# First attention run over the first 256 keys alone, projection operands taken over in three pieces, and a reordered start

### What does this kernel compute?

```python
phi   = w_phi @ x + b_phi          # 64 x 1024
theta = (w_theta @ x + b_theta).T  # 1024 x 64
g     = (w_g @ x + b_g).T          # 1024 x 64
y     = softmax(theta @ phi, axis=-1) @ g
x1    = w_mask @ y.T + b_mask + x
# second layer
q = w1b @ relu(w1a @ x1 + b1a) + b1b   # 16 x 1024
k = w2b @ relu(w2a @ x1 + b2a) + b2b
out = x1 + x1 @ softmax(q.T @ k, axis=-1).T
```

### What was edited?

The first run, (0, 0), covers key unit 0 alone and (0, 1) covers units 1 to 3. The projections go to three banks (`acc[0]`, `st[1]`, `acc[1]`) in pieces of 256, 256 and 512 pixels, and theta and phi are taken over piece by piece, partly by GpSimd. The first maximum is over 256 keys: `nat` holds 2 x 256 scores of one key unit, reduced in one instruction. `theta_first` is a copy of the first quarter with its own maximum row. The dummies go from 10 to 7, the fold and all of g (three pieces) behind the first spread, and the head of `STEPS` is reordered. The diff, cut to its core:

```diff
-WARM_UP = 10
+WARM_UP = 7
+PIECES = (slice(0, QUART), slice(QUART, HALF), slice(HALF, N))
...
-NAT = [(0, c, h) for q in range(0, CHUNKS, 2) for h in range(2) for c in (q, q + 1)]
+FIRST_UNITS = 2
+NAT = [None] * FIRST_UNITS + [(0, i, 1) for i in range(2)]
+NAT += [(0, c, h) for q in range(2, CHUNKS, 2) for h in range(2) for c in (q, q + 1)]
 NAT += [(1, 2 * (t - QUARTERS) + i, h) for t, h in RUNS_1 for i in range(2)]
 NAT += [(1, 2 * (WHOLE - QUARTERS) + i, 1) for i in range(2)]
 STEPS = [
-    ("st", 0, 0), "nat",
-    ("st", 0, 1), ("negmax", 0, 1), "nat", ("values", 0, 0), "g1", "nat",
-    ("st", 0, 2), "nat", ("combine", 1, 0), ("values", 0, 1),
-    ("st", 0, 3), ("negmax", 1, 0), ("values", 0, 2), "nat",
-    ("st", 1, 0), ("values", 0, 3), "nat",
+    ("st", 0, 0), ("g", 0), "nat", "nat", ("g", 1), ("values", 0, 0), ("negmax", 0, 1), "nat", "nat", ("g", 2),
+    ("st", 0, 1),
+    ("st", 0, 2), "nat", ("values", 0, 1), "nat",
+    ("st", 0, 3), ("values", 0, 2), ("combine", 1, 0), ("negmax", 1, 0), "nat", ("values", 0, 3),
+    ("st", 1, 0), "nat",
...
-NEGMAX = {(0, 0): 0, (0, 1): 1, **{run: n + 2 for run, n in order("combine").items()}}
+NEGMAX = {(0, 1): 0, **{run: n + 1 for run, n in order("combine").items()}}
...
+NAT_RING = banks(*(("nat", n) for n in range(FIRST_UNITS)), *filter(in_nat, STEPS))
+POST_RING = banks(("negmax", 0, 0), ("fold",), *filter(in_post, STEPS))
...
+    if t == 0:
+        return ((t, 0), range(1)) if u == 0 else ((t, 1), range(1, UNITS))
...
+        theta_first = sb("theta_first", [CI + 1, QUART], f32r)
...
+        first_max = sb("first_max", [P, 2, FIRST_UNITS + 1], f32r)
...
+        def proj(p):
+            pixels = PIECES[p].stop - PIECES[p].start
+            return (acc[0].rearrange("p a b -> p (a b)"), st[1], acc[1].rearrange("p a b -> p (a b)"))[p][:, :pixels]
...
+            if (t, h) == (0, 0):
+                return theta_first, slice(0, QUART), MAX_ROW_0
+            return (theta_max, quart(t), MAX_ROW_0) if t < QUARTERS else (q, quart(t), MAX_ROWS_1[h])
...
+            def nat_of_unit(u):
+                ring = NAT_RING["nat", u]
+                take(nat_left[ring], (part_max_ready, u + 1))
+                pe.wait_ge(theta_max_ready, 1)
+                pe.wait_ge(phi_one_ready[u], 1)
+                for i in range(2):
+                    last = mm(nat[ring][:, i * QUART:(i + 1) * QUART], theta_max[:, chunk(i)], phi_one[:, quart(u)],
+                              start=True, stop=True)
+                last.then_inc(nat_ready, 1)
...
+                if (t, h) == (0, 0):
+                    pe.wait_ge(part_max_ready, 1)
+                else:
+                    pe.wait_ge(negmax_ready, NEGMAX[t, h] + 1)
...
+                elif n == 1:
+                    for semaphore, value in projection_left(1):
+                        pe.wait_ge(semaphore, value)
...
             pe.wait_ge(warm_ready, 1)
             for _ in range(WARM_UP):
-                mm(st[0][:, 0:P], warm[:, :], warm[:, :], start=True, stop=True)
+                mm(nat[0][:, 0:P], warm[:, :], warm[:, :], start=True, stop=True)
             pe.wait_ge(first_loaded, 16)
-            for h in range(2):
-                projection(h)
+            projection(0)
+            projection(1)
             pe.wait_ge(rows_ready, 2)
-            fold()
-            nat_scores(0)
-            nat_scores(1)
-            g_values(0)
-            nat_scores(2)
-            nat_scores(3)
+            nat_of_unit(0)
+            projection(2)
             pe.wait_ge(ident_ready, 1)
             spread_negmax(0, 0)
+            nat_of_unit(1)
+            fold()
             pe.wait_ge(ones_ready, 2)
...
             theta_high(0)
+            phi_high(0)
             phi_with_one(1)
+            theta_high(1)
+            place_negmax(0, 0)
             folded()
-            phi_high(0)
-            phi_high(1)
-            g_copied(0)
-            place_negmax(0, 0)
             for name, *of in STEPS:
                 if name in part:
                     part[name](*of)
-                if (name, *of) == ("exp", 0, 0):
-                    theta_high(1)
+                if (name, *of) == ("g_copied", 1):
+                    theta_high(2)
...
+            def maxima_of_unit(u):
+                dve.wait_ge(nat_ready, u + 1)
+                vec.reduce_max(first_max[:, :, u], nat[NAT_RING["nat", u]][:, :].rearrange("p (c k) -> p c k", c=2), AX.X,
+                               negate=True).then_inc(part_max_ready, 1)
...
+            def combine_first():
+                dve.wait_ge(part_max_ready, FIRST_UNITS + 2)
+                vec.tensor_reduce(negmax[:, 0, 1, :], first_max[:, :, :].bitcast(f32), AX.X, ALU.min).then_inc(negmax_ready, 1)
+                dve.wait_ge(negmax_ready, 1)
+                vec.tensor_tensor(own[:, 0, :], negmax[:, 0, 1, :].bitcast(f32), first_max[:, :, 0].bitcast(f32),
+                                  ALU.subtract).then_inc(own_ready, 1)
...
             phi_with_one(0)
-            theta_low(0, HALF)
-            maxima(0)
-            maxima(1)
-            combine(0, 0)
+            theta_low(0)
             phi_low(0)
-            maxima(2)
-            maxima(3)
-            combine(0, 1)
+            maxima_of_unit(0)
+            phi_with_one(2)
+            maxima_of_unit(1)
             phi_low(1)
             for name, *of in STEPS:
                 if name in part:
                     part[name](*of)
-                if (name, *of) == ("exp", 0, 1):
-                    theta_low(HALF, N)
+                if (name, *of) == ("max", FIRST_UNITS + 1):
+                    combine_first()
+                    theta_low(1)
+                    phi_low(2)
+                    theta_low(2)
...
+            def phi_copied(p):
+                pool.wait_ge(phi_one_ready[p], 1)
+                gp.tensor_copy(phi[CI:, PIECES[p]], phi_one[:CI, PIECES[p]]).then_inc(phi_hi_ready[p], 1)
             pool.wait_ge(ident_ready, 1)
-            theta_copied(0, QUART)
-            pool.wait_ge(theta_hi_ready, 1)
             gp.memset(g_val[:, :, P:], 1.0).then_inc(ones_ready, 1)
             gp.memset(v_val[:, :, P:], 1.0).then_inc(ones_ready, 1)
             pool.wait_ge(ones_ready, 2)
-            theta_copied(QUART, HALF)
-            theta_copied(HALF, N)
+            theta_copied(0)
+            pool.wait_ge(theta_hi_ready, 1)
+            gp.tensor_copy(theta_first[:CI, :], theta_max[:CI, PIECES[0]]).then_inc(theta_first_ready, 1)
+            pool.wait_ge(theta_first_ready, 1)
+            phi_copied(1)
+            theta_copied(1)
+            phi_copied(2)
+            theta_copied(2)
```

More of the change, by code:

```diff
@@ L77 @@
     "nat": ["max"], "negmax": ["place"], "st": ["exp"], "values": ["close"], "turn": ["copy_x1"],
-    "g1": ["g1_copied"], "conv": ["hid", "hid_lo"], "k": ["k_hi", "k_lo"], "q": ["q_hi", "q_lo"]}
-count = 4
+    "g": ["g_copied"], "conv": ["hid", "hid_lo"], "k": ["k_hi", "k_lo"], "q": ["q_hi", "q_lo"]}
+count = FIRST_UNITS
 for n, step in enumerate(STEPS):
@@ L105, in in_post @@
 def in_post(step):
-    return step[0] in ("g1", "turn", "conv", "k", "q") or step[0] == "negmax" and not in_nat(step)
-NAT_RING = banks(*(("nat", n) for n in range(4)), *filter(in_nat, STEPS))
-POST_RING = banks(("fold",), ("g0",), ("negmax", 0, 0), *filter(in_post, STEPS))
+    return step[0] in ("g", "turn", "conv", "k", "q") or step[0] == "negmax" and not in_nat(step)
+NAT_RING = banks(*(("nat", n) for n in range(FIRST_UNITS)), *filter(in_nat, STEPS))
+POST_RING = banks(("negmax", 0, 0), ("fold",), *filter(in_post, STEPS))
 def run_of(t, u):
@@ L116, in run_of, with piece_of @@
         return (t, 0), range(UNITS)
+    if t == 0:
+        return ((t, 0), range(1)) if u == 0 else ((t, 1), range(1, UNITS))
     h = u // (UNITS // 2)
     return (t, h), range(h * UNITS // 2, (h + 1) * UNITS // 2)
+def piece_of(t):
+    return min(t, len(PIECES) - 1)
 def attention_program(nc, x, x_turned, first_weights, value_weights, late_weights, out):
@@ L188, in attention_program @@
         theta_hi_ready = sem("theta_hi_ready")
+        theta_first_ready = sem("theta_first_ready")
         theta_lo_ready = sem("theta_lo_ready")
-        phi_one_ready = [sem(f"phi_one_ready{h}") for h in range(2)]
-        phi_hi_ready = sem("phi_hi_ready")
+        phi_one_ready = [sem(f"phi_one_ready{p}") for p in range(len(PIECES))]
+        phi_hi_ready = [sem(f"phi_hi_ready{p}") for p in range(len(PIECES))]
         phi_lo_ready = sem("phi_lo_ready")
@@ L202, in attention_program @@
         negmax_spread = sem("negmax_spread")
-        negmax_placed = {(t, h): sem(f"negmax{t}_{h}_placed") for t, h in NEGMAX}
+        negmax_placed = {(t, h): sem(f"negmax{t}_{h}_placed") for t, h in SPREAD}
         st_ready = sem("st_ready")
@@ L232, in chunk @@
             return slice(c * P, (c + 1) * P)
-        def proj(start, stop):
-            bank = acc[start // HALF].rearrange("p a b -> p (a b)")
```

(143 more changed lines are left out.)

1 line of the change is left out of this document (removed).

### Where does the old version spend its time?

One profiled execution on the slowest core, in us unless ns is written; L12 is line 12 of the kernel. 1 busy time (PEld: TensorE's weight loads), 2 busy tenths in 40 slices (PEclk: granted clock), 3 DMA queues, 4 the chain that ended last, 5 costly groups with the idle time before them and its releaser, 6 DMA issues.

```text
span 70.2 us, 1372 instructions; the slowest of 8 cores (68.6 to 70.2 us)
## 1 busy us (share of the span) xinstructions
PE 65.4 (93%) x480; PEld 61.5 (88%) x480; DVE 42.1 (60%) x101; ACT 40.0 (57%) x84; POOL 6.6 (9%) x15
## 2 busy tenths in 40 slices
PE   3999996999999999999999999998999999999940
PEld 3998874999999999999998998897999999999930
DVE  0000799999459806992279657903976869957050
ACT  0800795866733476844974759389446846646400
POOL 6700220197000000000000000000000000000000
PEclk9999999999999999999999999999999999999999
DMA  0971370000000000000000000000000000022202
GB/s 1 230 95 51 117 294 0 0 0 0 9 0 0 0 0 0 0 0 9 5 5 0 0 0 0 9 0 0 0 0 0 0 0 0 9 75 75 75 0 75
DMA packets 1812, 1.99 MB, mean 28 GB/s; under 512 B 205, under 2 KB 1678, under 8 KB 1806
## 3 DMA queue, kind: packets, MB, share of 16 engines
q1 hardware_dynamic: 1584, 1.77, 9.0%
q10 hardware_dynamic: 222, 0.14, 0.8%
HBM read 1.38 MB, written 0.52 MB: 27 GB/s over the span
## 4 chain that ended last, share of the span: by engine, by line
PE 86%; ACT 7%; DVE 2%; issue 1%
PE acc L399 38%; PE nat L343 10%; PE st L439 7%; PE st L369 6%; PE st L370 5%; PE st L372 5%; PE acc L307 4%; PE post L399 2%; PE post L418 2%; ACT phi L462 2%; PE nat L351 2%; PE post L351 2%; PE post L410 1%; PE post L325 1%; PE post L427 1%; DVE res L656 1%
## 5 line engine op out<-in xcount | busy, mean ns | idle before, releaser
L496 ACT ACTIVATE probs<-st 128x512 f32<-128x512 f32 x32 | 19.1, 596 | 12.9 <-PE st L370 7.4
L591 DVE TENSOR_REDUCE part_max<-nat 128x1 f32<-128x512 f32 x32 | 21.1, 687 | 3.2 <-PE nat L343 2.7
L399 PE MATMUL acc<-g_val,probs 128*128 128x129 f32 x128 | 17.0, 275 | 0.0
L399 PEld LDWEIGHTS acc<-g_val,probs 128*128 128x128 f32 x128 | 16.2, 191 | 0.4
L399 PE MATMUL acc<-v_val,probs 128*128 128x129 f32 x112 | 15.4, 277 | 0.0
L399 PEld LDWEIGHTS acc<-v_val,probs 128*128 128x128 f32 x112 | 14.2, 191 | 0.4
L369 PE MATMUL st<-theta,phi 128*128 128x256 f32 x32 | 8.9, 298 | 0.6 <-ACT theta_max L512 0.6
L370 PE MATMUL st<-theta_max,phi_one 65*128 65x256 f32 x32 | 8.4, 283 | 0.0
L372 PE MATMUL st<-q,k 128*128 128x256 f32 x32 | 7.4, 312 | 0.0
L343 PE MATMUL nat<-phi_one,theta_max 65*128 65x512 f32 x16 | 7.0, 460 | 0.0
L369 PEld LDWEIGHTS st<-theta,phi 128*128 128x128 f32 x32 | 6.1, 190 | 0.9 <-issue 0.9
(11 more groups left out here) (74 smaller groups left out, 79.3 us busy)
## 6 DMA issues: line engine op xcount, KB each, us to landing
x_sb<-x_dram SPq DMA_DIRECT2D x4, 128.0 KB, 3.5
xt<-x_turned_dram SPq DMA_DIRECT2D x1, 512.0 KB, 4.1
out_dram<-res SPq DMA_DIRECT2D x3, 128.0 KB, 1.9
w_late<-late_dram SPq DMA_DIRECT2D x1, 192.0 KB, 4.2
out_dram<-res SPq DMA_DIRECT2D x2, 64.0 KB, 1.7
w_first<-w_dram ACTq DMA_DIRECT2D x1, 68.0 KB, 2.8
w_value<-value_dram ACTq DMA_DIRECT2D x1, 65.0 KB
```

The costliest lines, as they stand in the source:

```text
L399: last = mm(sums_of(n, c), probs[t, u][:, i, chunk(c)], value[:, 2 * u + i, :], start=clears, stop=u == units[-1] and i == 1, skip_group_c ...
L496: run(probs[t, u][:, :, :], st[n % 2][:, :].rearrange("p (m n) -> p m n", m=2), ACT.Exp).then_inc(probs_ready, 1)
L591: vec.reduce_max(part_max[:, layer, c, h:h + 1], nat[NAT_RING["nat", n]][:, :], AX.X, negate=False).then_inc(part_max_ready, 1)
```

### How fast was the old version?

| what | value |
|---|---|
| time, median of 3 (lowest, highest) | 72.06 us (72.0, 79.36) |
| profiled execution: its own time, its span | 72.03 us, 70.2 us |
| spans of the 8 cores | 68.6 to 70.2 us |
| granted TensorE clock, all cores | 1.000 |
| busy PE, DVE, ACT, POOL | 65.4, 42.1, 40.0, 6.6 us |
| share of the chain that ended last: PE, ACT, DVE, issue | 86%, 7%, 2%, 1% |
| PE busy in 10-15, 15-20, 20-25, 50-65 us | 4.36, 5.00, 5.00, 15.00 us |
| DVE busy in 5-10, 10-15 us | 2.50, 4.74 us |

### What was predicted before the run?

The prediction took TensorE as the bound behind the start, so only its losses ahead of about 15 us counted: 1.2 + 1.0 - 0.7 = 1.5 us, from 72.06 to 70.5 us, range 69.6 to 71.9.

### What happened to the run time?

Change in run time: -0.7%.

The changed kernel takes 0.993 of the time before, 95% interval 0.991 to 0.995: 0.5 us gained of 72, where 1.5 us were forecast. The plain median of its 19 runs is 72.83 us, above that of before (71.99 us), because 12 of them (before: 1 of 19) took 72.7 us or more, and the ratio leaves such runs out on both sides.

A forecast was written before the change was run, and what follows sets the result against it.

The forecast's parts named there:

- What bounds the kernel: Behind the start TensorE bounds: busy 5.00 of 5.00 us from 15 us on, its work there unchanged.
- The earlier start: Opening of TensorE: six dummy records fewer, projections start at about 4.3 instead of 5.5 us, 1.2 us gained.
- The idle time: TensorE ahead of about 15 us: about 1.0 us of idling won by reordering, some 0.7 us lost to new waits.
- won: TensorE's idling for placing the maximum (0.64 us) and for folded weights (about 0.4 us): only about 1.0 us recoverable.
- given back: TensorE newly waits for the first theta piece, the first maximum and the folded weights: some 0.7 us together.
- the wait that it feared: Around 10 to 15 us: busy VectorE gets the second maximum late, which may hold run (0, 1); no separate size.
- The first score product: Start of the first score product on TensorE: estimated at 8.7 us instead of 11.74.
- The other side: Early TensorE gaps prolong half speed by some microseconds and VectorE's queue holds the spread of (0, 1): 72.3 us, slower.

### Why was the prediction wrong?

The change was forecast at 1.5 us, as a sum of 1.2 us of earlier start, 1.0 us of idle time won and 0.7 us given back. It brought 0.5 us. The direction was right, the size was not: a third of the gain came. By the ratio (0.993 of 71.99 us) the time is 71.5 us, inside the range of 69.6 to 71.9; the plain median of 72.83 us is outside it, above the kernel before.

**What bounds the kernel: right.** The forecast took TensorE as the bound and its work as unchanged. From the first projection to the second layer's first convolution (where both kernels issue the same list again) TensorE's records take 17.1 us at full speed in both.

**The earlier start: right in size.** 1.2 us were forecast, 1.27 us came: the first projection starts at 4.21 instead of 5.48 us. The landing that the forecast gave for it was a misreading that did no harm: 3.5 us is the median over the four quarters of x, and the first one landed at 3.3 to 3.6 us before (3.3 to 4.1 after), so on most cores the end of the seven dummies, not the data, sets the start. This is the whole gain. With only the dummies cut from 10 to 7, the kernel before falls to 0.992 (0.990 to 0.994) of its time, which is as much as the complete change brings (0.993).

**The idle time: this is the step that failed.** The forecast let the reordering win 0.3 us net (1.0 won, 0.7 given back). In fact it wins nothing. The changed kernel with its 10 dummies put back is slower than before, 1.006 (1.004 to 1.008); and between cores of each that run at full speed from the first projection on, TensorE needs 19.43 us instead of 18.67 to the second layer's first convolution, 0.76 us more. The term "won" was right: 1.0 us was forecast, and on core 0 the 0.82 us for placing the first maximum by ScalarE and the 0.33 us for the folded weights are gone, 1.15 us. The term "given back" was mis-sized: 0.7 us was forecast, 1.8 us came. The new waits on core 0 are 0.32 us for the first takeovers, 0.56 us for the first maximum, 0.38 us for a bank that VectorE still has to reduce and 0.23 us for an exponential, and the smaller steps add up to about 0.7 us instead of 0.4. The forecast had named the first two, and one for the folded weights that did not come; the wait that it feared, VectorE holding the spread of the second maximum, cost 0.16 us, and the bank and the exponential stand nowhere in it. With the half-speed projections (0.75 us before, 0.6 us after) core 0 lost 2.3 us before and loses 2.8 now.

**The main cause of the measured outcome** is thus: 1.27 us from the earlier start, less about half a microsecond (0.48 on core 0) that TensorE loses in addition, mostly waiting on VectorE's takeovers and maxima in the new order. That leaves 0.8 us on core 0, and 0.7 us between the slowest cores without the late landing; the last 0.2 us down to the 0.5 us of the measured time are not explained. That the order makes part of it is shown by one instruction: with theta's second low part (0.48 us) moved from ahead of three maxima into idle time of VectorE, the bank wait vanishes from the trace and the kernel takes 0.989 (0.986 to 0.991), though that interval still touches the one of the change (0.991 to 0.995). That it is order and not VectorE's total is shown too: with 0.76 us of its work given to ScalarE the maximum of quarter 1 comes at 17.16 instead of 17.17 us, and the time stays at 0.995 (0.992 to 0.997).

**The first score product: right and worth little.** 8.7 us were forecast and 8.68 measured, 3.0 us earlier than before. But the product of the next key unit starts at 13.30 instead of 12.50 us, since fold, g, the remaining `nat` products and the second maximum now stand between the two. The forecast said as much of the work; what it left out is VectorE's queue behind it: two maxima, three takeovers and another maximum in a row, from 10.20 to 14.68 us, and only then TensorE gets the bank that it waits for (0.38 us).

**The other side: seen, but given too little weight.** The forecast named gaps that keep TensorE at half speed as the way to a slower kernel of 72.3 us. It did happen, by late data: on core 7 of the profiled execution the second quarter of x landed at 6.01 us, the projection before it had ended, projection records still took 0.43 us each until 9.2 us, and the span is 70.9 us where the other cores have 68.9 to 69.7. Such a core fits the plain median of 72.83 us: 12 of the 19 executions of the change have at least one core of 70.9 us or more, while in the 6 with 10 dummies put back no core took over 70.7. That late data is the reason in all 12 is not shown, as only one of them was traced. The slowest of eight cores is set by such landings even where the clock is up: with the first maximum put ahead of phi's low part, a core with early data gained (23.44 us to the second layer's first convolution, 24.12 on core 0 of the change), a core whose quarter came at 6.2 us stood at 24.39, and the kernel took 0.995 (0.992 to 0.998). The forecast asked only when the first quarter lands, never when the second does.

What a split into smaller pieces costs an engine can be read here. VectorE's takeover of 256 columns takes 0.49 us and that of 512 takes 0.76 us, so two small ones cost 0.22 us more. The Trainium skill, page "Perfetto Trace Analysis", section "Optimizing Scalar/DVE Operations", says that grouping into larger operations helps a saturated engine, and that breaking up can help where the engine is not saturated but leaves bubbles on others. The trace shows that the larger operation takes less of the engine's time (0.76 us against twice 0.49), on an engine that was nearly saturated: VectorE was busy 9.73 of the 9.87 us from its first takeover to the maximum of quarter 1 before the change, and is busy 10.51 of 11.8 us after. The run with VectorE relieved by 0.76 us shows that here this extra time was not what cost.

Open: how the 0.5 us at the slowest core divides between late quarters of x and waits was not isolated; no run held the loads fixed. The single parts (-0.8% for the dummies, +0.6% for the reordering) do not add up to the -0.7% of both: with 10 dummies the reordering costs 0.6%, with 7 nothing that the intervals show. The reason was not pursued.

### What carries over to other kernels?

Moving work behind the first product makes, by itself, that product early and nothing else: judge a reordering by the first point at which both versions have done the same work, and add up issue spacings there. When two engines are both nearly full in a stage, list the queue of the second one by time before shortening the first one's; a freed slot is worth something only if an instruction that somebody waits for moves into it. Dummies that end when data is typically there expose the cores whose data comes later, and the slowest of eight sets the time; so look at every core's landings, and at the plain median beside the ratio, before cutting them.

### What did the runs show of the hardware?

TensorE's clock rises at different moments on cores of one execution. Before the change the trace's first record of the full granted clock (1.0) stands at 7.0 us on core 0 and at 5.4 us on core 1; after it at 6.1 us on core 0 and at 9.6 us on core 7. Ahead of that record the views print 1.00 as well, but the matmuls say otherwise: 256-column float32 projection records start 0.427 us apart on core 0 before until about 7 us, and 0.216 us apart on core 1 from 5.45 us on, the levels of 1.2 and 2.4 GHz. TensorE had been busy with dummies since 1.06 us on both. The difference is 0.76 us at the second layer's first convolution (19.43 against 18.67 us). The Trainium skill, page "TensorE: Matmul & The Clock Gate", section "What's actually happening", has low speed as the default state, which activity releases, with just these two levels; the trace agrees with both levels, and 10 dummies cover the low stretch on some cores only.

The same quarter of x lands at very different times: the second one, issued at 1.17 us, landed at 4.0 to 5.7 us on the cores before and at 4.3 to 6.1 us on those after.

What such a late landing cost depended on the clock at that moment. On core 7 after, TensorE stood idle 0.80 us for that quarter while still at half speed, and the full granted clock is recorded from 9.6 us on; on core 3 of the kernel before with 7 dummies it was 0.76 us, and 9.8 us. Their spans are 70.9 and 71.3 us. Core 5 after waited longer, 1.17 us, but its full clock is recorded from 4.5 us on, and its span is 69.5 us (PE timeline):

```profile
6.18 0.70 PE L328 MATMUL st<-x_sb,w_first 128*128 128x256 f32 x2 [1.17 <-DMA x_sb<-x_dram]
```

A shorter stop at half speed, 0.42 us on core 5 of the kernel before with 7 dummies, did not have this effect: there the full clock is recorded from 5.8 us on.
